# Graph networks with residual norms: the second batch's first wide pass in fp32 on raw data, and the last aggregate in three parts

### What does this kernel compute?

```python
# adj: (8, 1024, 1024); x: (8, 1024, 64)
m = adj @ x;  x = LN(x + tanh(concat(x, m) @ W1 + b1) @ W2 + b2)       # layer k=0
x = LN(x + adj @ (x @ Wg) + bg)                                         # k=1
h = x @ W_embed;  h = relu(adj @ (h @ Wl[i] + bl[i])) for i in 0..2     # k=2,3,4
x = LN(x + (h @ W_proj + b_proj) * mask)
h = relu(adj @ (h @ Wi + bi)) for i in 0..2, from x                     # k=5,6,7
x = LN(x + (h @ W_out + b_out) * mask)
```

### What does the change do?

- The pass (1,1) no longer multiplies rounded `stat` with `a_hi` and `a_lo`, but fp32 `xn` with `raw`, two matmuls side by side, as layer 0 does (`aggregate_xn`), followed by the paired dense layer. Its rounding and splitting of `xn` are gone; the biased residual goes to `x_in`. The loads of the next adjacency matrix into `raw`, and of the next `x_in`, wait for this pass.
- VectorE does the norms of (1,0) and (1,1) between the splits of slots 1, 2 and 3.
- `DENSE_AT`: the dense layers of (1,0), (1,1) and (4,0), (4,1) have other places.
- The last aggregate (7,1) of the last pair is made in three parts of 4, 2 and 2 chunks of nodes (512, 256 and 256 columns), each with its own dense layer, norm and store; mask and residual are one instruction for each chunk.
- Five matmuls of 256 columns on zeros run on TensorE ahead of the first load.

```diff
-DENSE_AT |= {(0, 0): (4, 6), (0, 1): (5, 12), (7, 1): (6, 6), (1, 0): (5, 16), (1, 1): (5, 16)}
+DENSE_AT |= {(0, 0): (4, 6), (0, 1): (5, 12), (7, 1): (6, 6), (1, 0): (4, 4), (1, 1): (6, 6), (4, 0): (8, 8), (4, 1): (8, 8)}
...
+ON_RAW = ((0, 0), (0, 1), (1, 1))
...
+PARTS = [(0, HC), (HC, HC + 2), (HC + 2, CH)]
...
+        def last_y(p):
+            c0, c1 = PARTS[p]
+            return work[0][:, c0 * D:c1 * D].rearrange("p (c d) -> p c d", d=D)
+
+        def last_agg(p):
+            return (agg[1][:, 0:HALF], agg[1][:, HALF:HALF + 2 * P], agg[0][:, 0:2 * P])[p]
+
+        def last_den(p):
+            return (den[1][:, 0:HC * D], den[1][:, HALF:HALF + 2 * D], den[0][:, 0:2 * D])[p]
+
+        def last_sq(p):
+            c0, c1 = PARTS[p]
+            return work[0][:, HALF + c0 * D:HALF + c1 * D].rearrange("p (c d) -> p c d", d=D)
...
                             sp.wait_ge(agg_done[1 - s], n_agg(0, 1, u if s == 1 else u - 1))
+                        if s == 0:
+                            sp.wait_ge(agg_done[1], n_agg(1, 1, u - 1))
                         sp.wait_ge(a_lo_ready[j], b)
...
                     sp.wait_ge(agg_done[s], n_agg(0, 1, u - 1))
+                    if s == 1:
+                        sp.wait_ge(y_done[s], n_node(1, 1, u - 1))
                 sp.dma_start(x_in[s][:], x[batch(s, u)]).then_inc(x_loaded[s], 16)
...
+            def store_parts(u):
+                for p, (c0, c1) in enumerate(PARTS):
+                    sp.wait_ge(ln_scaled[1], n_node(7, 0, u) + p)
+                    sp.dma_start(out[batch(1, u), :, c0:c1, :], spare[:, c0:c1, :]).then_inc(out_stored, 16)
...
-                pool.wait_ge(stat_ready[s], n_stat(k + 1, 1, u))
+                if (k + 1, s) in ON_RAW:
+                    pool.wait_ge(ln_scaled[s], n_node(k, 1, u))
+                else:
+                    pool.wait_ge(stat_ready[s], n_stat(k + 1, s, 1, u))
                 term = per_feature("gcn") if k == 0 else spare[:]
-                nc.gpsimd.tensor_tensor(xn[s][:], xn[s][:], term, ALU.add).then_inc(xb_ready[s], 1)
+                nc.gpsimd.tensor_tensor(biased(s, k + 1)[:], xn[s][:], term, ALU.add).then_inc(xb_ready[s], 1)
...
             def take_aggregate(k, s, u, halves=range(2)):
 
+                if (k, s) in ON_RAW:
+
+                    act.wait_ge(agg_done[s], n_agg(k, 1, u))
+                    nc.scalar.activation(work[s][:, 0:HALF], agg[s][:, 0:HALF], ACT.Copy).then_inc(work_ready[s], 2)
+                    return
                 for h in halves:
                     act.wait_ge(agg_done[s], n_agg(k, h, u))
                     nc.scalar.activation(work[s][:, cols(h)], agg[s][:, cols(h)],
                                          ACT.Copy if k == 1 else ACT.Relu).then_inc(work_ready[s], 1)
+
+            def last_refill(u, p):
+
+                c0, c1 = PARTS[p]
+                act.wait_ge(agg_done[1], n_agg(7, 0, u) + p)
+                nc.scalar.activation(work[1][:, c0 * P:c1 * P], last_agg(p), ACT.Relu).then_inc(work_ready[1], 1)
+
+            def last_norm(u, p):
+
+                act.wait_ge(y_done[1], n_node(7, 0, u) + p)
+                nc.scalar.activation(last_sq(p), last_y(p), ACT.Square, scale=D ** -0.5).then_inc(ln_squared[1], 1)
+                act.wait_ge(ln_sqsum[1], n_node(7, 0, u) + p)
+                nc.scalar.activation(ln_d[1][:, slice(*PARTS[p])], ln_q[1][:, slice(*PARTS[p])], ACT.Sqrt,
+                                     bias=eps[:, 0:1]).then_inc(ln_std[1], 1)
...
                 else:
-                    for s in range(2):
-                        finish(7, s, u)
-                        norm(7, s, u)
+                    finish(7, 0, u)
+                    norm(7, 0, u)
+                    act.wait_ge(ln_scaled[0], n_node(7, 1, u))
+                    last_refill(u, 0)
+                    last_refill(u, 1)
+                    last_norm(u, 0)
+                    last_norm(u, 1)
+                    last_refill(u, 2)
+                    last_norm(u, 2)
...
-                if k < 7:
+                if k < 7 and (k + 1, s) not in ON_RAW:
                     for h in range(2):
                         split_stat(s, u, k + 1, features_of(xn[s], k + 1, h), h)
+
+            def last_norm(u, p):
+
+                c0, c1 = PARTS[p]
+                dve.wait_ge(mask_loaded[1], (u + 1) * 16)
+                dve.wait_ge(xb_ready[1], n_residual(7, u))
+                dve.wait_ge(node_done[1], n_dense(7, 0, u) + 2 * p)
+                for i, c in enumerate(range(c0, c1)):
+                    ins = nc.vector.scalar_tensor_tensor(out=last_y(p)[:, i, :], in0=last_den(p)[:, i * D:(i + 1) * D],
+                                                         scalar=mk[1][:, c:c + 1], in1=xn[1][:, c, :], op0=ALU.mult, op1=ALU.add)
+                ins.then_inc(y_done[1], 1)
+                dve.wait_ge(ln_squared[1], n_node(7, 0, u) + p)
+                nc.vector.tensor_reduce(ln_q[1][:, c0:c1], last_sq(p), AX_X, ALU.add).then_inc(ln_sqsum[1], 1)
+                dve.wait_ge(ln_std[1], n_std(7, 0, u) + p)
+                nc.vector.reciprocal(ln_d[1][:, c0:c1], ln_d[1][:, c0:c1]).then_inc(ln_rstd[1], 1)
+                if p == 0:
+                    dve.wait_ge(out_stored, batch(0, u) * 16 + 16)
+                dve.wait_ge(ln_rstd[1], n_node(7, 0, u) + p)
+                nc.vector.tensor_tensor(spare[:, c0:c1, :], last_y(p), ln_d[1][:, c0:c1].unsqueeze(2).to_broadcast([P, c1 - c0, D]),
+                                        ALU.mult).then_inc(ln_scaled[1], 1)
 
             def finish(k, s, u):
 
...
+            nc.vector.memset(spare[:], 0.0).then_inc(idle_set, 1)
...
             def pair(u, more):
-                if not begins(u):
-                    split_adj(1, u, range(1, 2))
                 norm(0, 1, u)
-                split_adj(1, u, range(1 if begins(u) else 2, SLOTS))
-                for k, s in ORDER[2:-2]:
+                split_adj(1, u, range(1, 2))
+                norm(1, 0, u)
+                split_adj(1, u, range(2, 3))
+                norm(1, 1, u)
+                split_adj(1, u, range(3, SLOTS))
+                for k, s in ORDER[4:-2]:
                     finish(k, s, u)
...
                 else:
-                    for s in range(2):
-                        norm(7, s, u)
+                    norm(7, 0, u)
+                    dve.wait_ge(ln_scaled[0], n_node(7, 1, u))
+                    for p in range(len(PARTS)):
+                        last_norm(u, p)
...
+                    elif (k, s) not in ON_RAW:
...
+                    pe.wait_ge(work_ready[s], n_work(k, 1, u))
+                    for half in paired_layer(den[s], s, NODE_W[k]):
+                        half.then_inc(node_done[s], 1)
 
             def second_dense(k, s, u):
...
+            def aggregate_xn(s, u, start, stop):
+
+                for n in list(range(CH * 2))[start:stop]:
+                    c, h = divmod(n, 2)
+                    if c % HC == 0 and h == 0:
+                        pe.wait_ge(ln_scaled[s], n_node(0, c // HC, u))
+                    ins = nc.tensor.matmul(agg[s][rows(h), 0:HALF], xn[s][:, c, :], raw[:, c, cols(h)],
+                                           start=(c == 0), stop=(c == CH - 1))
+                    if c == CH - 1:
+                        ins.then_inc(agg_done[s], 1)
+
             def aggregate(k, s, u, start, stop):
...
                 last = len(terms) - 1
-                if (k, s) == (1, 1):
-                    steps = [(c, i, h) for i in range(len(terms)) for c in range(CH) for h in range(2)]
-                else:
-                    steps = [(c, i, h) for h in range(2) for c in range(CH) for i in range(len(terms))]
+                steps = [(c, i, h) for h in range(2) for c in range(CH) for i in range(len(terms))]
                 for n, (c, i, h) in list(enumerate(steps))[start:stop]:
                     if i == 0 and h == 0 and c % HC == 0:
 
-                        pe.wait_ge(stat_ready[s], n_stat(k, c // HC, u))
-                    if k == 1 and c % 2 == 0 and h == 0:
-
-                        pe.wait_ge((a_hi_ready if i == 0 else a_lo_ready)[c // 2], batch(s, u) + 1)
+                        pe.wait_ge(stat_ready[s], n_stat(k, s, c // HC, u))
+                    if k == 1 + s and c % 2 == 0 and i == 0 and h == 0:
+
+                        pe.wait_ge(a_lo_ready[c // 2], batch(s, u) + 1)
                     src, at = terms[i]
                     stationary = xstat[s] if k in SUMMED_K else stat[s]
                     ins = nc.tensor.matmul(agg[s][:, cols(h)], stationary[:, c, at], src[s][:, c, cols(h)],
...
                         ins.then_inc(a_freed[s], 1)
 
+            def last_aggregate(u, p, start, stop):
+
+                c0, c1 = PARTS[p]
+                terms = [(a_hi, slice(0, P)), (a_hi, slice(P, 2 * P)), (a_lo, slice(0, P))]
+                steps = [(c, i) for c in range(CH) for i in range(len(terms))]
+                for c, i in steps[start:stop]:
```

(65 more changed lines are left out.)

### What did one profiled run look like?

How to read it: one execution, slowest core, us unless ns; L and a number is a source line. 1 busy time by engine, 2 the same in 40 slices (tenths; PEclk the granted TensorE clock), 3 DMA queues, 4 the chain that set the end, 5 groups by cost and what they waited for, 6 DMA issues and landing times.

```text
span 729.1 us, 9904 instructions
## 1 busy us (share of the span) xinstructions
PE 708.1 (97%) x4196; PEld 548.5 (75%) x4196; DVE 313.6 (43%) x532; ACT 278.6 (38%) x460; POOL 107.5 (15%) x113
## 2 busy tenths in 40 slices
PE   6889999999999999999999999999999999999996
PEld 1358888888557888888766788888855788888885
DVE  5674222522777221441567532232276743134213
ACT  5543322523455421441455432243255543125212
POOL 0351001000325100100035400100023520010000
PEclk9998999999999999999999999999999999999999
DMA  9850000000536000000153400000034000000000
GB/s 347 295 202 16 0 1 1 1 1 0 206 103 242 1 1 1 1 0 1 62 200 131 160 1 1 0 1 1 1 116 145 17 0 1 1 1 1 1 0 30
DMA packets 10108, 41.70 MB, mean 57 GB/s; under 512 B 2384, under 2 KB 2512, under 8 KB 5968
## 3 DMA queue, kind: packets, MB, share of 16 engines
q1 hardware_dynamic: 10064, 41.06, 15.7%
HBM read 38.96 MB, written 2.10 MB: 56 GB/s over the span
## 4 chain that ended last, share of the span: by engine, by line
PE 87%; DVE 6%; DMA 3%; ACT 2%; POOL 1%; issue 1%; SPq 0%; DVEq 0%
PE agg L891 67%; PE agg L861 6%; PE agg L783 4%; PE den L783 4%; DVE a_lo L577 3%; DMA raw<-adj_t 3%; PE den L770 3%; PE den L757 2%; POOL ln_d L362 1%; PE den L796 1%; DVE ln_q L648 1%; PE agg L808 1%; ACT work L468 1%; DVE work L642 0%; DVE xn L672 0%
## 5 line engine op out<-in xcount | busy, mean ns | idle before, releaser
L891 PE MATMUL agg<-a_hi,stat 128*128 128x512 f32 x1152 | 362.1, 394 | 0.8 <-DVE stat L583 0.8
L891 PEld LDWEIGHTS agg<-a_hi,stat 128*128 128x128 f32 x1152 | 212.8, 188 | 53.5 <-issue 8.1
L891 PE MATMUL agg<-a_lo,stat 128*128 128x512 f32 x640 | 240.3, 390 | 1.0 <-DVE a_lo L577 1.0
L891 PEld LDWEIGHTS agg<-a_lo,stat 128*128 128x128 f32 x640 | 120.1, 188 | 29.4 <-issue 3.2
L453 ACT ACTIVATE work<-agg 128x512 f32<-128x512 f32 x80 | 46.8, 596 | 181.6 <-PE agg L891 181.6
L891 PE MATMUL agg<-a_hi,xstat 128*128 128x512 f32 x256 | 102.0, 398 | 3.1 <-DVE xstat L583 3.1
L891 PE MATMUL agg<-a_lo,xstat 128*128 128x512 f32 x256 | 102.0, 398 | 0.0
L577 DVE TENSOR_TENSOR a_lo<-raw,a_hi 128x2048 fp32r<-128x2048 f32 x32 | 79.7, 2510 | 24.8 <-ACT a_hi L423 24.6
L600 DVE TENSOR_TENSOR work<-den,bias 128x512 f32<-128x512 f32 x32 | 22.2, 693 | 142.1 <-PE den L783 142.1
L511 ACT ACTIVATE stat<-work 128x512 fp32r<-128x512 f32 x64 | 40.5, 633 | 87.9 <-DVE work L600 87.9
L861 PE MATMUL agg<-raw,x_in 128*64 128x512 f32 x256 | 60.8, 617 | 9.6 <-DMA raw<-adj_t 9.6
(11 more groups left out here) (63 smaller groups left out, 552.6 us busy)
## 6 DMA issues: line engine op xcount, KB each, us to landing
raw<-adj_t SPq DMA_DIRECT2D x32, 1024.0 KB, 5.8
x_in<-x SPq DMA_DIRECT2D x8, 256.0 KB, 6.0
node_in<-x_feat SPq DMA_DIRECT2D x16, 128.0 KB, 6.1
out<-spare SPq DMA_DIRECT2D x8, 256.0 KB, 2.0
w_whole<-whole SPq DMA_DIRECT2D x1, 352.0 KB, 10.1
bias<-biases SPq DMA_DIRECT2D x1, 352.0 KB, 10.4
work<-weights SPq DMA_DIRECT2D x1, 320.0 KB, 11.2
mk<-mask SPq DMA_DIRECT2D x8, 4.0 KB, 7.2
```

The lines of the kernel that those rows point to most:

```text
L891: ins = nc.tensor.matmul(agg[s][:, cols(h)], stationary[:, c, at], src[s][:, c, cols(h)], start=(c == 0 and i == 0), stop=(c == CH - 1 and ...
```

### How fast was the old version?

| | |
|---|---|
| median of 3 runs | 730.47 us (729.5 to 731.51) |
| profiled execution | 730.89 us, span 729.1 us |
| busy: TensorE, VectorE, ScalarE, GpSimd | 97%, 43%, 38%, 15% |
| mean granted TensorE clock | 0.994 |
| TensorE idle on the loads of raw, in the first pair | 9.6 us |
| TensorE idle on xstat, a_lo, stat (VectorE) | 3.1, 1.0, 0.8 us |
| one weight load for a wide matmul (they overlap the matmuls) | 188 ns |
| the paired dense layer of k=0, 32 records | 0.69 us |

### What was predicted before the run?

The prediction took TensorE, busy for 97% of the span, as the bound. It summed -6.5 (first pair) + 0 (later pairs) - 1.7 (tail) = -8.2 us, giving 722.3 us, range 720.0 to 726.0.

### Faster or slower?

The kernel now needs 1.7% less time.

The changed kernel takes 717.41 us (median; 717.03 to 718.79), against 730.15 us for the kernel before, timed beside it; the ratio is 0.9827, 95% interval 0.9807 to 0.9847. The profiled spans are 729.1 and 716.0 us, so the two traces have 13.1 us to account for.

What follows compares the result with a forecast made beforehand.

Steps and rivals of the forecast that it cites:

- the first pair's stall goes: First pair: TensorE's waits of 0.96 us for a_lo and 2.13 us, and the slow-clock stretch behind them, should go.
- How much the stall was worth: First pair: both waits plus 3.4 us of low clock behind them, forecast together as -6.5 us.
- pass (1,1) costs as much as before: Pass (1,1): 7.3 us becomes 7.75 us on raw, +0.5 us, offset by its dense layer's -0.5 us.
- the later pairs come out even: Later pairs: pass (1,1) at +0.5 us and its dense layer at -0.5 us cancel, entered as 0.
- The dense layer of (1,1): In pass (1,1): 32 records in 1.15 us become the paired form at 0.69 us, -0.5 us.
- The short waits of the later pairs: Later pairs: their few short waits were called worth 0.5 us at most; the sum entered 0.
- the three-part tail saves 1.7 us: Behind the last aggregate: 4.6 us from copy to store shrinks to 2.9 us, -1.7 us.
- the idle matmuls gain nothing: Head: the last slot's landing sets the end of that pass, so the idle matmuls gain nothing, whatever the clock.
- the strongest way to a slower kernel: Last pieces bound by 48 weight loads (+3.8 us), slot 3's split stalling four pairs about 2 us each: 734 us; slower 0.03.

### Why the forecast had the sign right and the size wrong

The change made the kernel 12.7 us faster (730.15 to 717.41); 8.2 us were forecast. The main cause is the pass (1,1), layer k=1 of a pair's second batch, on raw fp32 data, together with the norm of (1,0) moved ahead of two splits on VectorE. From the pass (1,0) to the lift, the dense layer behind the pass (2,0), 7.9 us came off in the first pair of batches, and 2.0 us came off each of the three later ones.

- **That the first pair's stall goes: right.** Before, TensorE waited 0.96 us for a_lo and 2.13 us for xstat, and the granted clock then was 0.50 and 0.65 in two windows of 4 us. After, it waits for neither and the clock is 1.00 in both. Both parts of the change are needed for it. With the raw pass but VectorE's old order the kernel took 723.98 us, waited 3.59 us for xstat, and the clock behind that was 0.57, half speed (1.2 GHz) for most of the window. With only the norm of (1,0) moved forward and the old fp32r pass it took 747.45 us, since (1,1) then waited 3.7 us for a_lo in every pair. The Trainium skill's page "TensorE: Matmul & The Clock Gate", section "Part 1: The HAM clock gate (the "warmup" mystery)", says that the throttled state is the default and that activity releases it; by that rule an idle stretch costs more than its own length. The traces agree: 3.1 us of waits cost 2.8 us more by the low clock behind them.
- **How much the stall was worth: nearly right.** I put waits and clock at 6.5 us. Before, (2,0) took 65.82 - 52.49 = 13.33 us to its lift in the first pair and 241.48 - 230.95 = 10.53 in the second, so the low clock cost 2.8 us, not 3.4; with the 3.1 us of waits that is 5.9 us. The first pair's other 2.0 us lie in the pass (1,1) and its dense layers, as in the later pairs.
- **That pass (1,1) costs as much as before, so that the later pairs come out even: wrong, the largest miss and the step that failed.** I multiplied a group of 8 records, 1.94 us, by four and got 7.75 us. A group's duration runs to the end of its last matmul, and that overlaps what follows: the next instruction started 1.77 us after the group did, and the whole pass took 7.03 us, 0.220 us a record. The old pass I took as 32 x 0.227 = 7.3 us; it took 7.79, because the steps at a dense layer or a wait are longer (0.33 us into one and 0.34 behind one instead of 0.23). So the pass gave 0.76 us where I had let it cost 0.5. The dense layer of (1,1) gave 0.46 us, as I had it, and that of (1,0), which stands inside (1,1), another 0.15, which I had left out. The short waits of the later pairs, 0.20 and 0.33 us each, I had put at 0.5 us at most in all and then at nothing. The page before gives them as more: of the 4.9 us that TensorE waited for xstat, a_lo and stat, the first pair had 3.3, which leaves 1.6. With them and the steps around them a later pair gained 2.0 us, and three of them 6.0 us, where the forecast had 0. With VectorE's old order and the raw pass a later pair still gained 1.4 us, at waits of the same length (0.54 us), which shows that the pass and its dense layers carry most of it.
- **That the three-part tail saves 1.7 us: wrong.** Behind TensorE it saves 1.9 us (7.0 to 5.1 us). But on TensorE the last aggregate ends 12.6 us after the narrow layer of (7,0), where it was 10.9: the dense layers of the first two parts (0.6 and 0.4 us) now stand among the matmuls instead of behind them, and 48 matmuls of 256 columns follow each other every 0.120 us, 5.8 us for what 24 of 512 columns did in 5.4. The rest, 0.3 us, lies in the longer steps around those two layers. Net 0.3 us. With the old tail alone put back the changed kernel took 717.27 us, the same. What I missed here is that I priced only what stands behind the last aggregate.
- **That the idle matmuls gain nothing: right for the time.** Without them the kernel took 717.52 us. The first slot's matmuls then took 3.45 us instead of 1.94, and the next slots' loads hid it.
- **What I named as the strongest way to a slower kernel did not come.** Weight loads of 0.19 us in the record did not set the pace of the 256-column matmuls, which went at 0.120 us each, and the last split, behind two norms, was never waited for.

Contention with GpSimd also made VectorE late, and I had no term for it. In the first pair before, three splits stand ahead of the norm of (1,0). The first took 2.29 us, the other two 3.13 and 3.18, beside two GpSimd instructions of about 3 us. These are VectorE's and GpSimd's rows, and the row of all 32 splits in the page before:

```profile
40.67 8.44 DVE L577 TENSOR_TENSOR a_lo<-raw,a_hi 128x2048 fp32r<-128x2048 f32 x3
...
40.90 3.01 POOL L382 TENSOR_TENSOR xn<-xn,bias 128x512 f32<-128x512 f32 x1 [1.51 <-DVE stat L583]
44.08 2.89 POOL L376 TENSOR_TENSOR spare<-mk,bias 128x512 f32<-128x512 f32 x1 [0.17 <-POOL xn L382]
...
L577 DVE TENSOR_TENSOR a_lo<-raw,a_hi 128x2048 fp32r<-128x2048 f32 x32 | 79.7, 2510 | 24.8 <-ACT a_hi L423 24.6
```

In the changed kernel all 32 splits took 2.28 to 2.29 us. So the two long ones held the norm back by 1.7 us, beside 3.1 us of waits of TensorE. The Trainium skill's page "SBUF — State Buffer", section "SBUF: two separate sides", says that VectorE with two SBUF inputs and a GpSimd instruction that reads SBUF take a shared pair of ports by an exclusive lock, whoever starts first. The traces agree in that the later one stretches. In the second pair before, a split that began at 213.18 us, 0.24 us behind a GpSimd addition of 1.27 us, took 3.17 us. An addition that began 0.23 us behind a split took 3.01 us, before (at 222.42) as after (at 214.66). How much of the 12.7 us comes from the splits no longer being stretched was not tested by itself.

### What carries over to other kernels?

Take the cost of a block of matmuls from the start of its first to the start of what follows, not from a group's duration, and count the longer steps at each interruption. A pass that comes in every pair multiplies an error by the number of pairs, and so does a short wait. When a stall is to be removed by reordering one engine, check what its displaced work feeds: moving one norm forward made this kernel 17 us slower by itself, and with a pass that no longer needs the displaced work it gained. When a last piece is cut smaller, add up what the cut puts onto the busy engine as well as what it takes from the end.

### What did the runs show of the hardware that was not expected?

- Two fp32 matmuls with 64 stationary columns, side by side in the two halves of the output partitions, are as fast as what they replace: 16 of them (32 records) took 7.03 us, and 32 fp32r matmuls with 128 stationary columns need 32 x 0.227 = 7.3 us at their steady pace. In this pass, with 64 features, the split into two fp32r parts bought nothing on TensorE. The Trainium skill's page "TensorEngine Tiling (Array Packing)", section "Theoretical Speedup", gives up to 2x for such a packing. The records here are 595 ns long on average and 220 ns apart, so they do overlap; no run has the same pass unpacked, so the factor itself is not shown.
- With the norm of (1,0) moved forward and the old fp32r pass, the clock fell behind 3.7 us of waiting that came in two pieces (1.63 and 2.10 us in the second pair, with 1.2 us of work between them), and it did so in each pair: the granted clock of a window of 4 us behind the waits was 0.57 to 0.71, between the levels of 1.2 and 2.4 GHz.
- The granted clock column reads 1.00 in the first 10 us of the kernel without idle matmuls although its first 8 records took 3.45 us instead of 1.94. In the head, record durations tell the speed and the column doesn't.
